# Convolution by symmetry: 48 of 64 products, made early by GpSimd and kept in DRAM

### What does this kernel compute?

```
# L1 "attention", for 16 heads of 8 channels; q is the normalized state,
# k and v are both ctx_2048; the sequence is the 256 channels
kv  = einsum('bhil,bhjl->bijhl', k_, v_)          # 8 x 8 products per head
y   = causal convolution of kv with ssm_kernel[h] over l
out = y + kv * D[h]
out = einsum('bijhl,bhil->bjhl', out, q_)
```

### What does the change do?

For each head and chunk only 48 of the 64 products are made: the rows j of 4 to 7 whole, and the corner i, j of 0 to 3. GpSimd makes them during the routed stage, from keys loaded in their own layout, and they go to DRAM; they are loaded again, eight heads deep, for the convolution. TensorE convolves each half in two matmuls, of 256 and 128 columns. ScalarE writes the missing quarter by mirroring: for c = 0 within PSUM, for c = 1 while it copies the sums to SBUF. VectorE multiplies with qT for c = 0, GpSimd for c = 1, and VectorE reduces both. ScalarE makes the skip diagonals in the steps of the shared expert. VectorE combines at four tiles in three steps of the shared expert instead of one in each, and normalizes the first twelve tiles without the last group; TensorE convolves head 0 ahead of the turning and half of head 1 within it.

```diff
-KVBUF = 4
+KVBUF = 8
+YSB = 3
+HH = HD // 2
+PAIRED = HD * HH + HH * HH
+CHUNKS = LH * KC
+KV_LAG = 3
...
# sync
+            def rows_step(n, nr):
+                if nr + 4 < BLK:
+                    next_rows(n + 4, nr % 2)
+                store_rows(n, nr % 2)
+                if 0 <= nr - KV_LAG < CHUNKS:
+                    store_products(n - KV_LAG, (nr - KV_LAG) % 2)
+                    if nr - KV_LAG + 2 < CHUNKS:
+                        load_keys(n - KV_LAG + 2, (nr - KV_LAG) % 2)
...
+            for k in range(KVBUF):
+                if k:
+                    sp.wait_ge(combined, 2 * k)
+                load_products(k, k)
             meet(sp, experts_done)
...
+            for h in range(KVBUF, LH):
+                sp.wait_ge(y_full, KC * (h - KVBUF + 1))
+                load_kernel(h, h % KVBUF)
+                load_products(h, h % KVBUF)
...
# gpsimd
+            def products(n):
+                u = n % 2
+                pool.wait_ge(alo_ready, U_ROUTED + n + KV_LAG + 1)
+                pool.wait_ge(ks_loaded[u], 16 * (n // 2 + 1))
+                if n >= 2:
+                    pool.wait_ge(kv_stored[u], 16 * (n // 2))
+                lo, hi = ks[u][:, :, 0:HH], ks[u][:, :, HH:]
+                pool.tensor_tensor(kvs[u][:, :, 0:HD * HH].rearrange("p b (j i) -> p b j i", j=HH), hi.unsqueeze(3).to_broadcast([P, B, HH, HD]),
+                                   ks[u].unsqueeze(2).to_broadcast([P, B, HH, HD]), ALU.mult)
+                pool.tensor_tensor(kvs[u][:, :, HD * HH:].rearrange("p b (j i) -> p b j i", j=HH), lo.unsqueeze(3).to_broadcast([P, B, HH, HH]),
+                                   lo.unsqueeze(2).to_broadcast([P, B, HH, HH]), ALU.mult).then_inc(kvs_ready, 1)
...
+            def add_skip(h):
+                k = h % KVBUF
+                pool.wait_ge(toep_loaded[k], 16 * (h // KVBUF + 1))
+                pool.wait_ge(diag_ready, h + 1)
+                pool.tensor_tensor(toep[k][:, 0:P], toep[k][:, 0:P], diag[:, h, :], ALU.add).then_inc(toep_ready, 1)
...
-            pool.tensor_tensor(diag[:], ident.unsqueeze(1).to_broadcast([P, LH, P]), skip[:].unsqueeze(2).to_broadcast([P, LH, P]), ALU.mult).then_inc(diag_ready, 1)
...
+            for h in range(LH):
+                pool.wait_ge(y_copied, h + 1)
+                y = ysb[h % YSB]
+                pool.tensor_tensor(y[:], y[:], qT[:, 1, :, h * HD:(h + 1) * HD].unsqueeze(2).to_broadcast([P, B, HD, HD]), ALU.mult).then_inc(prods1_ready, 1)
+                if h + KVBUF < LH:
+                    add_skip(h + KVBUF)
...
# scalar
+            for h in range(LH):
...
+                a.wait_ge(y_full, KC * h + 1)
+                a.activation(y0[:, :, 0:HH, HH:], y0[:, :, HH:, 0:HH].rearrange("p b i j -> p b j i"), ACT.Copy).then_inc(mirrored, 1)
+                a.wait_ge(y_full, KC * h + 2)
+                if h >= YSB:
+                    a.wait_ge(o_ready, KC * (h - YSB) + 2)
+                dst = ysb[h % YSB]
+                a.activation(dst[:, :, 0:HH, HH:], y1_[:, :, HH:, 0:HH].rearrange("p b i j -> p b j i"), ACT.Copy)
+                a.activation(dst[:, :, 0:HH, 0:HH], y1_[:, :, 0:HH, 0:HH], ACT.Copy)
+                a.activation(dst[:, :, HH:, :], y1_[:, :, HH:, :], ACT.Copy).then_inc(y_copied, 1)
...
# vector
-            LAG_C = 2
+            def combined_by(k):
+
+                return min(B, max(0, 4 * (k - 1) // 3))
...
+            for b in range(LAST):
+                normal(xq[:, b, :], b).then_inc(rows3_ready, 1)
             v.wait_ge(shared_added, GROUPS)
             for b in range(LAST, B):
                 row_stats_of(b)
-            row_means(0, B)
-            rsqrt(0, B)
-            for b in range(B):
+            row_means(LAST, B - LAST)
+            rsqrt(LAST, B - LAST)
+            for b in range(LAST, B):
                 normal(xq[:, b, :], b).then_inc(rows3_ready, 1)
...
+            for h in range(LH + 1):
+                if h < LH:
+                    n = KC * h
+                    y = ps[:, n % 4 * 2:n % 4 * 2 + 2, :].rearrange("p k (b j i) -> p (k b) j i", j=HD, i=HD)
+                    v.wait_ge(mirrored, h + 1)
+                    v.tensor_tensor(yq[h % 2][:], y, qT[:, 0, :, h * HD:(h + 1) * HD].unsqueeze(2).to_broadcast([P, B, HD, HD]), ALU.mult)\
+                        .then_inc(prods0_ready, 1)
+                if h > 0:
+                    v.wait_ge(prods1_ready, h)
+                    contract(h - 1, 1, ysb[(h - 1) % YSB])
+                if h < LH:
+                    v.wait_ge(prods0_ready, h + 1)
+                    contract(h, 0, yq[h % 2])
...
# tensor
+            def convolve(h, c):
+                k, n = h % KVBUF, KC * h + c
+                if c == 0:
+                    pe.wait_ge(kv_loaded[k], 16 * (h // KVBUF + 1))
+                    pe.wait_ge(toep_ready, h + 1)
+                if h >= 2:
+                    pe.wait_ge(y_copied if c else prods0_ready, h - 1)
+                for m in range(c + 1):
+                    w = toep[k][:, (c - m) * P:(c - m + 1) * P]
                     for half in range(2):
...
+                        pe.matmul(o[:, :, HH:, :], w, src[:, :, 0:HD * HH].rearrange("p b (j i) -> p b j i", j=HH), start=(m == 0), stop=False)
+                        mm = pe.matmul(o[:, :, 0:HH, 0:HH], w, src[:, :, HD * HH:].rearrange("p b (j i) -> p b j i", j=HH), start=False, stop=(m == c))
+                mm.then_inc(y_full, 1)
...
+            for c in range(KC):
+                convolve(0, c)
+            meet(pe, experts_done)
+            for b in range((GROUPS - 1) * GT):
+                turn_q(b)
+            convolve(1, 0)
+            for b in range((GROUPS - 1) * GT, B):
+                turn_q(b)
             pe.wait_ge(qt_ready, B)
+            convolve(1, 1)
+            for h in range(2, LH):
+                for c in range(KC):
+                    convolve(h, c)
```

More of the change, by code:

```diff
@@ L289, in build @@
         ys = [ffn(f"ys{i}", [P, D], F32) for i in range(2)]
+        ks = [wstage2[i][:, 0:B * HD].rearrange("p (b i) -> p b i", b=B) for i in range(2)]
+        kvs = [ffn(f"kvs{i}", [P, B, PAIRED], F32) for i in range(2)]
         PAD, PADE = B // 2, E // 2
@@ L333, in conv @@
             return nc.alloc_sbuf_tensor_at(name, shape, dt, offset=o)
-        kT = conv("kT", [P, KC, B, S], F32)
-        qT = conv("qT", [P, KC, B, S], F32)
-        kv = [conv(f"kv{i}", [P, KC, B, HD, HD], F32) for i in range(KVBUF)]
+        kv = [conv(f"kv{i}", [P, KC, B, PAIRED], F32) for i in range(KVBUF)]
         toep = [conv(f"toep{i}", [P, D], F32) for i in range(KVBUF)]
@@ L340, in build @@
         diag = conv("diag", [P, LH, P], F32)
-        yq = [conv(f"yq{i}", [P, B * HD, HD], F32) for i in range(2)]
+        yq = [conv(f"yq{i}", [P, B, HD, HD], F32) for i in range(2)]
+        ysb = [conv(f"ysb{i}", [P, B, HD, HD], F32) for i in range(YSB)]
         had = conv("had", [P, F2 // P, F2], F16)
@@ L345, in build @@
         oT = ffn("oT", [P, KC, B, S], F32)
+        qT = ffn("qT", [P, KC, B, S], F32)
         ffn_at = rest_at + 2 * D * 4
@@ L367, in build @@
         y_rows = nc.dram_tensor("y_rows", (BLK * P, D), F32).ap()
+        kv_rows = nc.dram_tensor("kv_rows", (CHUNKS, P, B * PAIRED), F32).ap()
         x0_loaded, x_loaded, consts_loaded, kv_weights_loaded, mask_loaded, setup_loaded = (
@@ L398, in build @@
         xst_full, xshi_ready, xslo_ready, ys_ready, combined = (sem(n) for n in ("xst_full", "xshi_ready", "xslo_ready", "ys_ready", "combined"))
-        kt_loaded, had_loaded, diag_ready, kv_ready, rows3_ready, xt3_full, qt_ready, y_full, y_used, o_ready, o_turned, conv_added = (
-            sem(n) for n in ("kt_loaded", "had_loaded", "diag_ready", "kv_ready", "rows3_ready", "xt3_full", "qt_ready", "y_full", "y_used", "o_ready",
-                             "o_turned", "conv_added"))
+        skip_loaded, kvs_ready, toep_ready = sem("skip_loaded"), sem("kvs_ready"), sem("toep_ready")
+        ks_loaded = [sem(f"ks_loaded{i}") for i in range(2)]
+        kv_stored = [sem(f"kv_stored{i}") for i in range(2)]
+        kv_loaded = [sem(f"kv_loaded{i}") for i in range(KVBUF)]
+        mirrored, y_copied, prods0_ready, prods1_ready = sem("mirrored"), sem("y_copied"), sem("prods0_ready"), sem("prods1_ready")
+        had_loaded, diag_ready, rows3_ready, xt3_full, qt_ready, y_full, o_ready, o_turned, conv_added = (
+            sem(n) for n in ("had_loaded", "diag_ready", "rows3_ready", "xt3_full", "qt_ready", "y_full", "o_ready", "o_turned", "conv_added"))
         toep_loaded = [sem(f"toep_loaded{i}") for i in range(KVBUF)]
@@ L608, in next_rows, with load_keys, store_products @@
                 load_rows(n, u)
+            def load_keys(m, u):
+                sp.dma_start(ks[u].rearrange("p b i -> p (b i)"), t["keys"][bass.ds(m, 1)].rearrange("a p x -> p (a x)")).then_inc(ks_loaded[u], 16)
+            def store_products(m, u):
+                sp.wait_ge(kvs_ready, m + 1)
```

(89 more changed lines are left out.)

### What did one profiled run look like?

How to read it: one execution, slowest core, us unless ns; L and a number is a source line. 1 busy time by engine, 2 the same in 40 slices (tenths; PEclk the granted TensorE clock), 3 DMA queues, 4 the chain that set the end, 5 groups by cost and what they waited for, 6 DMA issues and landing times.

```text
span 839.1 us, 19059 instructions
## 1 busy us (share of the span) xinstructions
PE 718.0 (86%) x5819; PEld 449.7 (54%) x5820; DVE 558.0 (66%) x1179; ACT 409.2 (49%) x782; POOL 321.3 (38%) x297
## 2 busy tenths in 40 slices
PE   3199999999995979969999999999938999757775
PEld 2167667767663645636666666656524444334443
DVE  5478888888875765423333333336797999989895
ACT  4158888888784534325555555542302000026664
POOL 2736656566662067200000000044592786013332
PEclk9599999999997689989999999999989999759998
DMA  9733232323300034201211111162200000000001
GB/s 305 250 114 101 90 95 82 106 87 84 87 21 20 1 117 147 83 20 51 63 50 62 50 63 50 51 228 69 65 10 7 26 25 20 0 1 6 26 25 45
DMA packets 47151, 58.75 MB, mean 70 GB/s; under 512 B 6658, under 2 KB 40194, under 8 KB 46852
## 3 DMA queue, kind: packets, MB, share of 16 engines
q1 hardware_dynamic: 44036, 49.81, 19.3%
q0 software_dynamic: 3072, 8.39, 3.0%
HBM read 36.42 MB, written 16.52 MB: 63 GB/s over the span
## 4 chain that ended last, share of the span: by engine, by line
PE 62%; DVE 18%; issue 10%; ACT 6%; DVEq 2%; DMA 1%; ACTq 1%; POOL 1%; SPq 0%; POOLq 0%
PE ps L1631 9%; PE ps L1503 6%; PE ps L1504 6%; PE ps L1505 6%; PE ps L1560 5%; PE ps L1561 4%; PE ps L1562 4%; PE ps L1432 2%; DVE smax L1039 2%; PE ps L1572 2%; PE ps L1434 2%; PE ps L1447 2%; PE ps L1448 2%; PE ps L1416 2%; ACT probs L811 2%
## 5 line engine op out<-in xcount | busy, mean ns | idle before, releaser
L671 POOL TENSOR_TENSOR plo<-probs,phi 128x512 f16<-128x512 f32 x96 | 115.0, 1208 | 79.5 <-ACT probs L811 78.8
L1156 DVE SCALAR_TENSOR_TENSOR act<-ps,sil 128x512 f32<-128x512 f32 x71 | 49.0, 691 | 139.2 <-ACT sil L840 139.2
L720 POOL DMA_INDIRECT xnorm<-y_rows,pos x32 | 30.6, 956 | 236.7 <-DMA y_rows<-ys 211.9
L840 ACT ACTIVATE sil<-ps 128x512 f32<-128x512 f32 x71 | 42.4, 597 | 113.5 <-PE ps L1562 63.2
L1039 DVE TENSOR_REDUCE smax<-ps 128x4 f32<-128x512 f32 x128 | 85.8, 682 | 15.5 <-PE ps L1434 15.4
L808 ACT ACTIVATE phi<-ps 128x512 f16<-128x512 f32 x128 | 77.6, 606 | 33.2 <-PE ps L1448 31.9
L1631 PE MATMUL ps<-kv,toep 128*128 128x512 f32 x192 | 85.2, 606 | 9.8 <-DVEq L413 9.2
L811 ACT ACTIVATE probs<-ps 128x512 f32<-128x512 f32 x128 | 77.3, 604 | 1.5 <-POOL plo L671 1.4
L1160 DVE TENSOR_TENSOR alo<-act,ahi 128x512 f16<-128x512 f32 x71 | 52.8, 744 | 30.5 <-ACT ahi L846 30.5
L846 ACT ACTIVATE ahi<-act 128x512 f16<-128x512 f32 x71 | 44.7, 629 | 52.8 <-DVE act L1156 52.8
L1432 PE MATMUL ps<-mqk,c 128*128 128x512 f16 x128 | 50.5, 394 | 21.2 <-issue 16.8
(11 more groups left out here) (243 smaller groups left out, 2004.6 us busy)
## 6 DMA issues: line engine op xcount, KB each, us to landing
wstage<-in_experts SPq DMA_DIRECT2D x32, 384.0 KB, 3.2
xs<-x_rows SPq DMA_DIRECT2D x39, 128.0 KB, 2.0
y_rows<-ys SPq DMA_DIRECT2D x39, 128.0 KB, 1.7
x_rows<-zeros SPq DMA_DIRECT2D x3, 1280.0 KB, 12.9
wstage<-in_experts SPq DMA_DIRECT2D x16, 192.0 KB, 2.5
ctxT<-in_ctxT SPq DMA_DIRECT2D x8, 256.0 KB, 2.6
qst<-qhi SPq DMA_DIRECT2D x16, 128.0 KB
kT<-in_ctxT SPq DMA_DIRECT2D x1, 2048.0 KB, 8.0
```

What stands on the lines that cost most here:

```text
L671: pool.tensor_tensor(plo[:, tr % 4, :], probs[:, tr % 2, :], phi[:, tr % 4, :], ALU.subtract).then_inc(plo_ready[0], 1)
```

### How fast was the old version?

| | |
|---|---|
| Time, median of 3 | 843.95 us (842.89 to 844.18) |
| Profiled execution, its own time | 841.07 us |
| Its span | 839.1 us |
| TensorE busy | 718.0 us (86%) |
| VectorE busy | 558.0 us (66%) |
| ScalarE busy | 409.2 us (49%) |
| GpSimd busy | 321.3 us (38%) |
| Busy from 645 to 727 us (82 us): TensorE, VectorE, GpSimd | 77.62, 75.34, 45.73 us |
| Busy from 606 to 645 us (39 us): TensorE, VectorE, GpSimd | 21.84, 32.25, 28.64 us |
| Busy from 300 to 550 us (250 us): TensorE, VectorE, GpSimd | 240.40, 97.21, 32.06 us |

### What did the forecast say?

TensorE mostly waits for VectorE before the convolution, then limits it, VectorE close behind. 843.95 - 17 (stretch to the full qT) - 15 (convolution) + 1 (routed-stage products) = 813 us, 8 in 10 between 799 and 827.

### What happened to the run time?

Change in run time: -4.0%.

The changed kernel takes 809.25 us (median of four, 808.56 to 810.35), beside 844.07 us for the kernel before (842.89 to 846.23). The ratio is 0.9595, with a 95% interval of 0.9564 to 0.9627: 34.8 us faster. The profiled execution took 810.35 us, with a span of 808.5 us; the one of before took 841.07 us with 839.1 us.

The account below looks back on a forecast made before the run.

Parts of the forecast that it names:

- Two terms of the sum: Gains forecast for the stretch up to the full qT, about 17 us, and the convolution behind it, about 15 us.
- One step: Routed stage: GpSimd's products start just after a subtraction, in VectorE's free time, charged 1 us.
- TensorE is the limit of the convolution, VectorE close behind: Convolution before the change: TensorE limits at 5.17 us per head, VectorE close behind at 4.87 us.
- A 128-column pass can't cover its weight load, so take 4.4 us per head: Convolution: a 0.108 us pass can't cover a 195 ns load; 4.9 us per head if loads limit fully, 4.4 taken.
- The drain: End of the convolution: about 2 us to drain after the remaining 64 us of heads.
- About 18 us to the full qT, 3 us for the denser combining, 17 us gained: From 606 us to the full qT: about 18 us instead of 38.65, less 3 us for denser combining in the expert loop.
- The products in the routed stage start just after a subtraction, in VectorE's free time, 1 us: Routed stage: the products fall in VectorE's free time behind a subtraction, for a charge of 1 us.
- The rival: Routed stage: 32 products block VectorE's subtraction, about 1.5 us per block, 48 us in all, giving 860 us; slower 0.05.
- The reloads from DRAM hide: Convolution: products reloaded from DRAM come eight heads ahead and should hide.

### Why was the prediction right, and which of its terms were off?

It forecast 813 us within 799 to 827; 809.25 us was measured. The direction and the range held. Two terms of the sum missed in opposite directions, 14.2 us where 17 were forecast and 19.1 where 15 were; that they nearly cancel is luck. One step came out right for another reason than the forecast gave.

**The main cause.** The kernel is faster for two things, and both are measured.

- The convolution behind the full qT shrank from 81.9 to 62.8 us, because TensorE streams 48 of 64 columns and VectorE, which was just as full, lost one of two multiplications. With the columns alone put back to 64 a head took 5.18 us instead of 3.93, this stretch 81.1 us and the kernel 830.02 us. With the multiplication given back to VectorE a head took 4.52 us, this stretch 72.9 us and the kernel 818.74 us. The gain needs both: the split without the narrower columns gives under 1 us of the 19.1, the narrower columns without the split 9.0, and these only together with VectorE's new order of work (below).
- GpSimd no longer makes its diagonal and first products while VectorE finishes the experts. With ten idle products of GpSimd put back at that place, and nothing else, the kernel took 821.28 us, and the full qT came 12.2 us later. The kernel before shows about the same sum. VectorE's combining there, 608 to 631.5 us (busy us, mean ns | idle before):

```profile
L1170 DVE SCALAR_TENSOR_TENSOR X<-xnorm,share,X 128x256 f32<-128x256 f32 x4 | 6.5, 1636 | 0.1
L1169 DVE SCALAR_TENSOR_TENSOR X<-xnorm,share,X 128x256 f32<-128x256 f32 x4 | 5.6, 1392 | 0.0
```

These eight took 12.1 us, where eight of 0.49 us, as in the kernel after, take 3.9 us; with the subtraction of 4.37 us that takes 0.69 us later, VectorE was held up by an estimated 11.9 us.

**"TensorE is the limit of the convolution, VectorE close behind": only half right.** In the kernel before VectorE was a limit as well, and ended last. Its timeline there (L1247 multiplies, L1250 reduces):

```profile
690.96 1.22 DVE L1247 TENSOR_TENSOR yq<-ps,qT 128x1024 f32<-128x1024 f32 x1
692.37 1.22 DVE L1250 TENSOR_REDUCE oT<-yq 128x1024 f32 x1 [0.19 <-DVE yq L1247]
693.50 1.22 DVE L1247 TENSOR_TENSOR yq<-ps,qT 128x1024 f32<-128x1024 f32 x1
```

Each reduction waited for the product just made, so a chunk took 693.50 - 690.96 = 2.54 us and a head 5.09 us, not the 4.87 us of the forecast. VectorE went on like this from 645.20 us to the end, 32 chunks in 81.4 us, without once waiting for TensorE; and TensorE, at 5.17 us per head, did not wait for VectorE until its matmuls were done at 722.3 us. The changed kernel also reorders VectorE's work, so that other operations lie between a product and its reduction. With the multiplication given back, that order ran at 4.52 us per head, and 16 x (5.09 - 4.52) = 9.1 us is the whole gain of the narrower columns without the split. With the old order, by an estimate from these rows, VectorE's 81.4 us would have stayed whatever TensorE did; no run tried that. After the change TensorE is the limit: it waits 0.6 us in all, and with the columns put back VectorE waited 19.3 us in 14 places.

**"A 128-column pass can't cover its weight load, so take 4.4 us per head": the mis-sized term.** It measured 3.93 us, within 1.3% of three quarters of the columns' time, 12 x 0.75 x 0.431 = 3.88 us. The load's recorded 195 ns was read as time that TensorE is held. In the trace two loads lie in 0.30 us and start 0.11 us apart, so the second is hidden under a 128-column pass of 0.108 us. The Trainium skill, in "TensorE: Matmul & The Clock Gate", section "LDWEIGHTS (loading the stationary operand)", gives a load as its columns divided by 1.2, in ns, about 107 ns for 128 columns; the 0.11 us between starts is in line with that, though it is also the pace of the 128-column passes and so only bounds a load from above, and the recorded duration is not.

**The drain: 2 us forecast, 4.9 us measured.** The sum left out that the last sums of chunk 1 go through three engines: after ScalarE's first copy, at 690.74 us, come its other copies, GpSimd's 2.34 us and VectorE's reduction. The timeline of the kernel after, ScalarE, GpSimd, VectorE:

```profile
690.74 0.38 ACT L963 ACTIVATE ysb<-ps 128x256 f32<-128x256 f32 x1 [2.25 <-PE ps L1713]
...
691.97 2.34 POOL L790 TENSOR_TENSOR ysb<-ysb,qT 128x1024 f32<-128x1024 f32 x1 [1.56 <-ACT ysb L965]
694.34 1.22 DVE L1316 TENSOR_REDUCE oT<-ysb 128x128 f32<-128x1024 f32 x1 [1.56 <-POOL ysb L790]
```

TensorE's wait for the last reduction, in the kernel before and in the kernel after (us in total, times, longest):

```profile
PE ps L1653 <- DVE oT L1250: 4.4, 1, 4.4
```

```profile
PE ps L1742 <- DVE oT L1316: 4.9, 1, 4.9
```

So the longer path costs about 0.5 us over before; the 2 us were too short for either kernel. Pace and drain together gave 19.1 us against 15 forecast.

**"About 18 us to the full qT, 3 us for the denser combining, 17 us gained": mechanism right, both sizes off.** Counted from the first routed correction, the silu of the last step but one came 245.2 us in, against 244.7 us before: the denser combining cost 0.5 us. From that silu (609.06 us) to the full qT (632.80 us) it took 23.7 us instead of 18. The forecast counted twelve normalizations as early; in fact only their statistics are, and 3.97 us of them stand at 621.72 us, behind a wait of 1.89 us. The program has TensorE run head 0 of the convolution ahead of the meeting of all engines, so VectorE, ready at 619.8 us, waits for head 0 to end. No run tried the two in the other order. The stretch gave 14.2 us from the first routed correction, 12 us on the clock of the spans.

**"The products in the routed stage start just after a subtraction, in VectorE's free time, 1 us": the cost right, the reason wrong.** The rival was that they would block VectorE's subtraction in every block and cost 48 us. In part they do block it. VectorE's subtraction, before and after (shortest, median and longest in ns, then first and last start):

```profile
L1160 DVE TENSOR_TENSOR alo<-act,ahi x55: 686/693/694, 292.7 to 546.0; 128x512 f16<-128x512 f32 x55
```

```profile
L1227 DVE TENSOR_TENSOR alo<-act,ahi x55: 686/693/1572, 294.5 to 548.5; 128x512 f16<-128x512 f32 x55
```

The timeline of the kernel after shows how:

```profile
427.57 1.04 POOL L761 TENSOR_TENSOR kvs<-wstage 128x512 f32<-128x512 f32 x1 [2.51 <-DMA wstage<-in_keys]
...
427.59 1.56 DVE L1227 TENSOR_TENSOR alo<-act,ahi 128x512 f16<-128x512 f32 x1 [0.36 <-ACT ahi L896]
```

30 of the 32 products did not start right behind a subtraction: they waited longer, for the DMA of their keys, and about every second one then met the next subtraction. Of the 39 subtractions of the routed stage 14 took 1.35 to 1.57 us instead of 0.69 us, 12 us in all. TensorE did not feel it. VectorE's routed correction, before and after:

```profile
L1210 DVE SCALAR_TENSOR_TENSOR xslo<-ps,xshi x39: 414/415/425, 361.7 to 540.6; 128x256 f16<-128x256 f32 x39
```

```profile
L1282 DVE SCALAR_TENSOR_TENSOR xslo<-ps,xshi x39: 414/415/425, 363.9 to 543.0; 128x256 f16<-128x256 f32 x39
```

The stage is 179.1 us long where it was 178.9. VectorE, busy 97.21 of the 250 us from 300 to 550 us before the change, had time to spare: 65 us of GpSimd's products cost 0.2 us there, and 21 us of them cost 12 us in the stretch where VectorE has no free time.

**"The reloads from DRAM hide": right.** The 768 KB of a head land in 4.4 us, longer than a head's 3.93 us, but eight heads are loaded ahead, and TensorE's waits in the convolution name no DMA.

### What carries over to other kernels?

Where two engines both run without waiting for each other, both have to be relieved: here VectorE's relief alone gave under 1 us, the narrower columns without it 9.0 us, both 19.1 us; so measure each half by putting it back. Work on GpSimd is priced by what VectorE has to do at that moment: move it to a stretch where VectorE has gaps, since an operation held up there costs nothing while the gaps cover it. To price a change of matmul width, take the spacing of matmuls at full stream, not the recorded duration of weight loads; to price VectorE, take the spacing of its operations with their waits for its own results.

### What did the runs show of the hardware?

- GpSimd and VectorE exclude each other for some operations and not for others. Beside ten GpSimd products, VectorE operations with two SBUF operands of 128 x 256 took 2.0 to 2.1 us instead of 0.5 us, about one GpSimd product each; with one operand in PSUM the time stayed at 0.68 us, and in the convolution a reduction of 128 x 1024 in SBUF took 1.22 us beside GpSimd, as in the kernel before. The Trainium skill, in "SBUF — State Buffer", section "SBUF: two separate sides", calls the port pair that these two share "an exclusive lock, not a bandwidth split", held for a whole instruction, and names VectorE operations with two SBUF inputs among those that need it; the trace agrees, with the 2.0 us beside the 0.68 us.
- VectorE operations of 128 x 1024, recorded at 1.21 us, followed one another at 1.13 us with the multiplication given back, so the sum of recorded means overstated a full VectorE by 8%: 4.87 against 4.52 us per head. In the kernel before, where each reduction read the product just made, it started 1.41 us behind that product, and the same sum understated the 5.09 us per head.
- Recorded weight loads of 0.19 us overlap, with 0.11 us from start to start.
